# A graph attention kernel whose gather buffer for source rows goes from two groups of tiles to four

### Which function is being tuned?

```python
def _L0_gnn_ref(...):                       # two layers
    src, dst = edge_index
    x = entity_emb                          # [12500, 128]
    rf = rel_emb[edge_type]                 # 200 relations
    for l in range(2):
        xj, xi = x[src], x[dst]             # 200000 rows of 128 each
        attn_in = jnp.concatenate([xj, rf, xi], axis=-1)
        h = jax.nn.leaky_relu(attn_in @ A1_w[l] + A1_b[l], negative_slope=0.2)
        e = h @ A2_w[l] + A2_b[l]
        alpha = segment_softmax(e, dst, n)
        gate = jax.nn.sigmoid(edge_conf * G_w[l] + G_b[l])
        base_msg = (xj @ Wv_w[l] + Wv_b[l]) * rf
        msg = (alpha * gate)[:, None] * base_msg
        agg = jax.ops.segment_sum(msg, dst, num_segments=n)
        x = jax.nn.relu(agg + x @ W0_w[l] + W0_b[l])
```

### What does the change do?

`got` becomes four groups deep, so each group of a batch has a place of its own, and each of the 16 tiles of a batch its own landing semaphore. The gathers of group g now wait for the product of group g-4 instead of g-2. TensorE and VectorE read the group's own place.

```diff
--- before.py
+++ after.py
@@ -810,7 +810,7 @@
         carry_tab = K.sb("carry_tab", [1, 2, 2, BATCH])
         dstc = K.sb("dstc", [P, 2, BATCH])
         row_sb = K.sb("row_sb", [P, 2, GROUP, 2, P], BF16)
-        got = K.sb("got", [P, 2, GROUP, 2, D])
+        got = K.sb("got", [P, GPB, GROUP, 2, D])
         hot = K.sb("hot", [P, 2, 4, GROUP, P], BF16)
         bent = K.sb("bent", [P, GROUP, D])
         unread = K.sb("unread", [P, 2, GROUP, D], BF16)
@@ -842,7 +842,7 @@
         norm_in = [K.sem(f"norm_in{i}") for i in range(2)]
         sums_in = [K.sem(f"sums_in{i}") for i in range(2)]
         rows_in = [K.sem(f"rows_in{i}") for i in range(2)]
-        got_in = [K.gather_sem(C.root, f"got_in{i}") for i in range(2 * GROUP)]
+        got_in = [K.gather_sem(C.root, f"got_in{i}") for i in range(BATCH)]
         cleared = K.sem("cleared")
         passed = K.sem("passed")
         hot_ready = K.sem("hot_ready")
@@ -921,11 +921,11 @@
                 k = k0 + par
                 pool.wait_ge(index_in[par], k0 * 16 + 32)
                 for g in range(GPB):
-                    wait_alone(pool, msg_ready, k * GPB + (g - 1), passed)
+                    wait_alone(pool, msg_ready, k * GPB + (g - GPB + 1), passed)
                     for j in range(GROUP):
-                        n = g % 2 * GROUP + j
+                        n = g * GROUP + j
                         pool.indirect_dma_start(
-                            got[:, g % 2, j, :, :].rearrange("p f d -> p (f d)"), None, C.source_tab,
+                            got[:, g, j, :, :].rearrange("p f d -> p (f d)"), None, C.source_tab,
                             bass.IndirectOffsetOnAxis(ap=index[:, par, g * GROUP + j:g * GROUP + j + 1], axis=0)
                         ).then_inc(got_in[n], 16)
             run_batches(pool, emit)
@@ -969,9 +969,8 @@
                                           node_q[:, bass.ds(place[j] + s * D, D)],
                                           start=False, stop=False, skip_group_check=True)
                         for j in range(GROUP):
-                            pe.wait_ge(got_in[g % 2 * GROUP + j], k0 * (16 * GPB // 2)
-                                       + (par * GPB // 2 + g // 2 + 1) * 16)
-                            last_mm = pe.matmul(z_ps[g % 2][:, j, 0:D], C.ident[:, :], got[:, g % 2, j, 0, :],
+                            pe.wait_ge(got_in[g * GROUP + j], k * 16 + 16)
+                            last_mm = pe.matmul(z_ps[g % 2][:, j, 0:D], C.ident[:, :], got[:, g, j, 0, :],
                                                 start=False, stop=True, skip_group_check=True)
                         last_mm.then_inc(z_ready, 1)
                     if sums:
@@ -1115,7 +1114,7 @@
                     if sums:
                         dve.wait_ge(pair_summed, k * (BATCH // 2) + ((g + 1) * (GROUP // 2) - BATCH))
                     dve.wait_ge(straight_summed, k * GPB + (g + 1))
-                    dve.tensor_tensor(msg[:, par, g * GROUP:(g + 1) * GROUP, 0:D], got[:, g % 2, :, 1, :],
+                    dve.tensor_tensor(msg[:, par, g * GROUP:(g + 1) * GROUP, 0:D], got[:, g, :, 1, :],
                                       z_ps[g % 2][:, :, D:2 * D], ALU.mult).then_inc(msg_ready, 1)
 
                 def done(n, lag=1):
```

### What did one profiled run look like?

How to read it: one execution, slowest core, us unless ns; L and a number is a source line. 1 busy time by engine, 2 the same in 40 slices (tenths; PEclk the granted TensorE clock), 3 DMA queues, 4 the chain that set the end, 5 groups by cost and what they waited for, 6 DMA issues and landing times. The chain is left out here.

```text
span 7930.5 us, 194551 instructions
## 1 busy us (share of the span) xinstructions
PE 6038.0 (76%) x46725; PEld 5005.7 (63%) x46725; DVE 5353.8 (68%) x15840; ACT 3711.5 (47%) x19399; POOL 4926.4 (62%) x5032
## 2 busy tenths in 40 slices
PE   1589999999999958999999999996155555555554
PEld 0278888888888835888888888885133333333332
DVE  3878888888888877888888888887533333333334
ACT  0367777777777744777777777775000000000002
POOL 0066667666666614766666666663277777777771
PEclk9999999999999979999999999997555555555556
DMA  5344454445445434455445444454322222222223
GB/s 122 104 129 140 138 140 138 137 139 140 137 140 140 135 106 139 137 140 141 137 139 139 141 138 138 139 138 122 101 53 53 53 53 53 53 53 53 53 53 107
DMA packets 709911, 894.58 MB, mean 113 GB/s; under 512 B 326064, under 2 KB 455000, under 8 KB 709848
## 3 DMA queue, kind: packets, MB, share of 16 engines
q0 software_dynamic: 214032, 548.99, 25.0%
q1 hardware_dynamic: 495815, 344.88, 16.0%
HBM read 824.24 MB, written 68.91 MB: 113 GB/s over the span
## 5 line engine op out<-in xcount | busy, mean ns | idle before, releaser
L927 POOL DMA_INDIRECT a_got<-source_tab,a_index x3328 | 3323.6, 999 | 1514.0 <-issue 1002.2
L964 PE MATMUL a_z_ps<-rel_tabs,a_hot 128*128 128x256 bf16 x16640 | 2387.2, 275 | 55.6 <-DVE a_hot L1069 39.9
L1331 PE MATMUL s_sum_ps<-s_got,s_sel 128*128 128x129 f32 x3328 | 1148.2, 478 | 1125.4 <-DVE s_sel L1347 910.7
L1313 POOL DMA_INDIRECT s_got<-h_tab,s_index x1664 | 1584.4, 952 | 509.9 <-issue 434.4
L1331 PEld LDWEIGHTS s_sum_ps<-s_got,s_sel 128*128 128x128 f32 x3328 | 800.9, 318 | 1472.6 <-DVE acc L1357 705.3
L964 PEld LDWEIGHTS a_z_ps<-rel_tabs,a_hot 128*128 128x128 bf16 x16640 | 1466.6, 98 | 253.4 <-issue 64.1
L1357 DVE TENSOR_TENSOR acc<-acc,s_sum_ps 128x129 f32 x1664 | 481.9, 290 | 1332.3 <-PE s_sum_ps L1331 1215.6
L1069 DVE TENSOR_SCALAR a_hot<-a_row_sb,iota_part 128x512 bf16<-128x512 bf16 x3336 | 1234.6, 371 | 183.1 <-DMA a_row_sb<-row_tab 182.5
L974 PE MATMUL a_z_ps<-a_got,ident 128*128 128x128 f32 x6656 | 1079.0, 292 | 256.0 <-DMA a_got<-source_tab,a_index 249.0
L1015 ACT ACTIVATE a_msg<-a_msg,a_wgt 128x128 f32<-128x128 f32 x3328 | 1064.4, 403 | 155.6 <-DVE a_wgt L1139 155.6
L1101 DVE SCALAR_TENSOR_TENSOR acc<-acc,a_shrink,a_sum_ps 128x129 f32 x3328 | 1109.9, 334 | 9.3 <-DVE acc L1101 2.4
(11 more groups left out here) (194 smaller groups left out, 5218.7 us busy)
## 6 DMA issues: line engine op xcount, KB each, us to landing
a_row_sb<-row_tab SPq DMA_DIRECT2D x834, 256.0 KB
a_got<-source_tab,a_index POOLq DMA_INDIRECT x3328
s_got<-h_tab,s_index POOLq DMA_INDIRECT x1664, 2.5
source_tab<-n_out SPq DMA_DIRECT2D x196, 128.0 KB, 1.7
own_tab<-n_out SPq DMA_DIRECT2D x196, 64.0 KB, 1.5
m_own<-own_tab SPq DMA_DIRECT2D x28, 448.0 KB, 3.7
a_gate<-gate_tab SPq DMA_DIRECT2D x416, 8.0 KB
skip_tab<-l_other SPq DMA_DIRECT2D x1, 6272.0 KB
```

Source lines behind the costliest of these rows:

```text
L927: pool.indirect_dma_start(got[:, g % 2, j, :, :].rearrange("p f d -> p (f d)"), None, C.source_tab, bass.IndirectOffsetOnAxis(ap=index[:, ...
L964: pe.matmul(z_ps[g % 2][:, j, :], hot[:, g % 2, pack, j, :], C.rel_tabs[:, n, :, :].rearrange("p f d -> p (f d)"), start=(n == 0 and j % 2 ...
L1313: pool.indirect_dma_start(got[:, g, j, 0:D], None, C.h_tab, bass.IndirectOffsetOnAxis(ap=index[:, par, n:n + 1], axis=0)).then_inc(got_in[ ...
L1331: mm = pe.matmul(sum_ps[j // 2][:, j % 2, 0:AW], sel[:, g % 2, j, :], got[:, g, j, :], start=True, stop=True)
```

### How long did it take before?

| | before |
|---|---|
| time, median of 3 (lowest to highest) | 7921.81 us (7920.85 to 7923.7) |
| span of the profiled execution, from first to last instruction | 7930.5 us |
| TensorE busy | 6038.0 us (76%) |
| VectorE busy | 5353.8 us (68%) |
| GpSimd busy | 4926.4 us (62%) |
| ScalarE busy | 3711.5 us (47%) |
| gathers into `got` | 3328, 999 ns each on GpSimd |

### What did the forecast say?

The round trip through the gather buffer was taken to bound the two attention layers: 832 groups times (5.79 - 5.38) = 341 us off 7921.8, about 7580 us, range 7480 to 7720.

### Faster or slower?

The edit saved 1.8% of the run time.

| | before | after |
|---|---|---|
| time, median | 7922.76 us | 7781.06 us |
| lowest to highest | 7920.85 to 7927.69 | 7777.42 to 7783.43 |
| ratio after/before | | 0.9818, 95% interval 0.9804 to 0.9832 |
| span of the profiled execution | 7930.5 us | 7779.0 us |
| GpSimd busy | 4926.4 us | 5268.4 us |

The account below looks back on a forecast made before the run.

Parts of the forecast that it names:

- the mechanism of the gain: Gather buffer: with four groups GpSimd runs up to three ahead; its 232.3 us product waits and TensorE's tile waits leave.
- the price of a group on GpSimd: Gathers in the attention layers: 1586.2 us busy plus 483.3 of issue over 397.5 groups, 5.21 us per group.
- a second term: Pace per group: GpSimd and TensorE, chained through double-buffered sums, don't both reach the 5.2 us floor; 5.38 taken.
- The feared loss: Row-table loads delayed by gathers: VectorE's row wait grows by what TensorE's loses, time about 7930 us; same 0.05.
- The floor itself: Attention layers' group loop: 5.2 us per group estimated as the floor of two engines at once, GpSimd and TensorE.
- small extra matmuls: TensorE: an undisturbed group takes 5.34 us with a batch's small extra matmuls included, which not every group has.

### Why was the prediction wrong?

The direction and the mechanism of the gain were right, but the gain was 141.7 us and not 341. GpSimd could refill half of the buffer only after VectorE's product of the group that lay there, and with room for more groups that wait went. With the old wait put back into the changed kernel, its larger buffer and its semaphores kept, the time was 7908.45 us, 0.9991 of the kernel before.

The step that failed is the price of a group on GpSimd. The prediction took 5.21 us, the busy time and the gaps of the kernel before, as a rate that the change wouldn't touch, and from that and TensorE's cost it took 5.38 us as the new pace. The measured pace is 5.62 us, and it is GpSimd's own: four gathers of 1.101 us and four gaps of 0.30 us. The gathers became longer, from 0.998 us in the stretch of before, and four times that is 0.41 us, the whole way from 5.21 to 5.62. The lines of the gathers over the whole run (count, busy us, mean ns, idle before), first of the kernel before, then of the changed one:

```profile
...
L927 POOL DMA_INDIRECT a_got<-source_tab,a_index x3328 | 3323.6, 999 | 1514.0 <-issue 1002.2
...
```

```profile
...
L927 POOL DMA_INDIRECT a_got<-source_tab,a_index x3328 | 3665.4, 1101 | 1021.9 <-issue 902.6
...
```

The idle time fell by 492.1 us and the busy time rose by 341.8 us. The difference, 150.3 us, is the gain, 151.5 us between the two profiled spans. So two thirds of what the change removed came back as longer gathers.

That GpSimd sets the pace shows in the changed kernel's waits, 500 to 2700 us (total us, times, longest):

```profile
...
POOL a_got L927 <- issue: 423.5, 1389, 0.3
...
POOL a_got L927 <- DVE a_msg L1117: 40.2, 132, 0.3
...
POOL a_got L927 <- DMA a_blk_q<-block_tab: 13.7, 45, 0.3
...
```

The longest idle time is 0.3 us, the gap that stands between any two gathers. GpSimd runs without a stop, yet never gets far ahead. With three of the four groups allowed the kernel took 7778.57 us, the same, so the fourth group isn't used.

What makes the gathers longer is VectorE. These are gathers and VectorE instructions of the changed kernel in order of time (start us, us):

```profile
...
2004.19 0.41 DVE L1158 TENSOR_TENSOR_SCAN a_before<-a_mask,a_logit 16x128 f32<-16x128 f32 x1
...
2004.30 2.02 POOL L927 DMA_INDIRECT a_got<-source_tab,a_index  x1 [0.30 <-issue]
...
2004.53 0.39 DVE L1160 TENSOR_TENSOR_SCAN a_after<-a_mask,a_logit 16x128 f32<-16x128 f32 x1
2004.84 0.65 DVE L1080 TENSOR_TENSOR a_sel<-iota_free,a_dstc 128x512 f32<-128x512 f32 x1
...
2008.87 0.67 DVE L1107 TENSOR_TENSOR a_bent<-a_bent,a_sign 128x512 f32<-128x512 f32 x1
...
2009.14 1.23 POOL L927 DMA_INDIRECT a_got<-source_tab,a_index  x1 [0.30 <-issue]
...
2010.67 1.49 POOL L927 DMA_INDIRECT a_got<-source_tab,a_index  x1 [0.30 <-DVE a_msg L1117]
2010.67 0.66 DVE L1080 TENSOR_TENSOR a_sel<-iota_free,a_dstc 128x512 f32<-128x512 f32 x1
...
2012.47 0.95 POOL L927 DMA_INDIRECT a_got<-source_tab,a_index  x1 [0.30 <-issue]
...
```

The selector comparison of 2004.84 (it makes the matrices by which messages are summed) ends at 2005.49 and the gather that began before it at 2006.32, 0.83 us later. The two scans that run just before this selector read two tensors from SBUF as well, and the gather began while the first of them ran. The product with the signs (L1107) ends at 2009.54, its gather at 2010.37, again 0.83 us. The next selector ends at 2011.33, its gather at 2012.16, 0.83 us. The gather at 2012.47, with no such instruction at its start, takes 0.95 us. Counted over 500 to 2700 us, 594 of 1566 gathers are over 30 ns longer than the median of 949 ns, 238.8 us in all; 348 of them, with 195.6 us, end 0.83 us after a selector comparison (to within 0.02 us), 113 with 34.0 us after the product with the signs, 128 with 8.8 us after a comparison that makes one-hot matrices from the row table. No long gather follows the product into `msg`, which reads one input from SBUF and one from PSUM. The selectors and the product with the signs read two tensors from SBUF.

The Trainium skill, SBUF — State Buffer, section Who interferes with whom, says that such a VectorE instruction contends with a GpSimd instruction that reads SBUF, because its second input comes through the read interface that the two engines share, and that the later of the two waits for the end of the other. The trace agrees for the gathers, with the 0.83 us above. Their times show no wait the other way round: the 159 selectors that began 0.3 us or more into a gather took 0.65 to 0.69 us, like all others. The gathers take their row numbers from SBUF; that it is this read that waits, about 0.12 us into a gather, is inferred from 0.949 less 0.83 us.

The test was to move one of the selector's two inputs to PSUM. With that edit alone the changed kernel took 7666.25 us, against 7778.57 us of the kernel with three groups in use that ran beside it and 7781.06 us of the changed kernel itself; the mean gather fell from 1101 to 1006 ns, and TensorE waited for no gathered tile, where it had waited 61.5 us before matmuls. In the changed kernel 250 gathers had a selector running 0.12 us after their start and for at least 0.04 us more, and all 250 were stretched; with that input in PSUM it was 4 of 248. This is the main cause of the small gain: once the gathers run without a stop, VectorE's selectors and the product with the signs hold them up by 229.6 us in 2200 (195.6 and 34.0), where it was 74.6 us in 2300 before (45.0 and 29.6). Of a group's pace that is 0.59 us after and 0.19 before, and the 0.40 us between them are nearly all of the 0.41 us by which GpSimd's price was too low. The part of the product with the signs was not tested by an edit of its own.

Why it got worse with the change is read from the two traces, not tested. VectorE runs the selectors of the next group right after a product. In the kernel before, a group's first gather began 0.81 us after the end of the product that it waited for. In three of four groups the selectors end 0.60 to 0.85 us after that product, so the wait let them pass; in the fourth, where two scans come between, they end 1.23 us after it, and there the first gather took 1.25 us on average. Before the change 125 gathers in 2300 us were held by a selector in all; after it 348 in 2200 us were. Most likely this is because the gathers no longer wait for a product, so that one is under way or about to start when a selector does.

The changed kernel took 201 us more than the forecast. With the selectors out of the way 115 of them are gone, and 86 stay: these are a second term that was mis-sized. The prediction took 5.2 us as the floor of GpSimd and TensorE and added 0.18 us because two chained engines don't both reach it. With the selectors out of the way the pace was 5.48 us, 0.10 us above that sum, though TensorE then waited for no gathered tile. Here is the stretch of that run (busy and count of PE, PEld, DVE, ACT, POOL):

```profile
...
500.00:2650.00 2150.00, 2082.25 (x20002) 1862.60 (x20000) 1853.56 (x5785) 1648.78 (x8825) 1580.90 (x1572) 1.00 0.51 146
...
```

TensorE is busy 97% of it, but it is busy 96% of the changed kernel's stretch too, so the share doesn't tell what holds it. It waits for VectorE's additions to the sums (54.0 us before matmuls, 96.9 us before weight loads). The floor itself was about right, though the prediction thought that not every group has small extra matmuls, and each has two or four of them: counted over this run, two of a batch's four groups take 4.93 and 5.34 us in the median and wait for nothing before a matmul. The other two take 5.62 and 5.99 us, and only these wait for the additions, 0.28 and 0.27 us each on average before matmuls, which is less than half of what they take longer than the two with as many small matmuls. What sets 5.48 us stays open.

The feared loss, row-table loads delayed by the gathers, didn't come: VectorE's wait for rows fell from 89.3 us in 2300 to 53.3 us in 2200. Some tiles do land late: by the packets of the DMA queue, the eighth tile of a batch landed 4.1 us after its gather began in the median, where the median of all tiles of the changed kernel is 2.7 us (the gather begun at 2003.05, for whose tile TensorE waits at 2007.65, is one of them). But it landed 4.1 us after it in the kernel before as well.

### What carries over to other kernels?

The rate of an engine that was part of a round trip is not known from its busy time in that round trip: split its instructions into undisturbed ones and stretched ones, and ask what the stretched ones end with, before the mean is taken as its floor. A wait can shield an engine from another one's work; when it goes, part of what it hid comes back. Where GpSimd's gathers set the pace, look at VectorE's instructions with two SBUF inputs, and try one of the inputs in PSUM.

### What did the runs show of the hardware?

In the changed kernel a gather of 128 rows of 1 KB, its row numbers in SBUF, takes 949 ns of GpSimd in the median and up to 2068 ns. The gathers that a selector comparison or the product with the signs stretched, both with two SBUF inputs, ended 0.81 to 0.84 us after that instruction, in the kernel before and in the changed one. A gather that a selector comparison of 0.67 us held was longer by 0.56 us on average (195.6 us over 348); some 31 of the 195.6 us passed before the selector began, nearly all while a scan with two SBUF inputs ran. A comparison of the same size and time, 667 ns, with one input in PSUM cost them nothing: from 500 to 2650 us of that run no stretched gather ends 0.81 to 0.84 us after one.
